# Eight-core attention and ternary FFN layer: projections in groups of four, weight preparation moved behind them

## What was changed

Every list of projections that is spread over the groups of a unit goes out four at a time where it went out two at a time, so half as many groups have some, and the items that were third and fourth stand earlier. The steps of the weight preparation, which were one a group (units 0 to 6) or one or two a group (units 8 to 14), are now one in every fifth group and, on ScalarE and VectorE, 1 step behind the evacuation of each V projection and 2 (before unit 7) or 3 (from unit 8) behind that of each K or Q projection. SyncE and GpSimd, which have no evacuation, take the same number of steps at the end of the group. In the first half the steps begin in unit 1, where they began in unit 0 at group 8. The final calls that run each generator to its end stay where they were.

```diff
     def spread(u, lst, lo, hi):
-        for i in range(0, len(lst), 2):
-            at[(u, lo + i * (hi - lo) // len(lst))] += lst[i:i + 2]
+        for i in range(0, len(lst), 4):
+            at[(u, lo + i * (hi - lo) // len(lst))] += lst[i:i + 4]
...
     if (u, g) == (6, 11) or (u, g) == (NU - 2, 19):
         return 10 ** 6
-    if u < 7:
-        return 1 if (0, 8) <= (u, g) < (6, 11) else 0
-    return (1 if g % 4 == 3 else 2) if 8 <= u < NU - 1 else 0
+    return 1 if g % 5 == 4 and (0 < u < 6 or 8 <= u < NU - 1) else 0
+
+
+def item_steps(u, item):
+
+    if 0 < u < 7 and (u < 6 or item[0] != "v") or 8 <= u < NU - 1:
+        return 1 if item[0] == "v" else 2 if u < 7 else 3
+    return 0
+
+
+def all_steps(u, g):
+    return prep_steps(u, g) + sum(item_steps(u, item) for item in PROJ[(u, g)])
...
# SyncE
-                pump(gens[u // 8], prep_steps(u, g))
+                pump(gens[u // 8], all_steps(u, g))
...
# ScalarE
                     if i < len(PROJ[(u, g)]):
                         evacuate(PROJ[(u, g)][i], 7 - i % 2)
+                        pump(gens[u // 8], item_steps(u, PROJ[(u, g)][i]))
...
# VectorE
                     if i < len(PROJ[(u, g)]):
                         low(PROJ[(u, g)][i], 7 - i % 2)
+                        pump(gens[u // 8], item_steps(u, PROJ[(u, g)][i]))
...
# GpSimd
-                pump(gens[u // 8], prep_steps(u, g))
+                pump(gens[u // 8], all_steps(u, g))
```

## The computation

```python
# x: [16, 2048, 1024]; 16 heads of 64; inner size 4096
q, k, v = x @ Wq, x @ Wk, x @ Wv                      # per head
scores = 0.125 * einsum('bqhd,bkhd->bhqk', q, k) - 50.0 * causal
o = einsum('bhqk,bkhd->bqhd', softmax(scores), v) @ Wr
x = layernorm(x + o)

def weight_quant(w):                                  # needs the mean of all of w first
    scale = 1.0 / clip(mean(abs(w)), 1e-05)
    return clip(round(w * scale), -1.0, 1.0) / scale  # -1, 0, 1
# act_quant: rows of x to 8-bit integers
h = silu(act_quant(x) @ weight_quant(w_gate).T) * (act_quant(x) @ weight_quant(w_up).T)
x = layernorm(x + act_quant(h) @ weight_quant(w_down).T)
```

## Where the time went without the edit

| | us |
|---|---|
| median of 3 runs | 3791.1 |
| the runs | 3790.67, 3791.1, 4038.34 |
| the profiled execution | 3789.29 |
| its span, slowest core | 3787.8 (cores: 3780.2 to 3787.8) |
| TensorE matmul busy | 3739.2 (99%) |
| VectorE busy | 2399.5 (63%) |
| ScalarE busy | 1413.9 (37%) |
| GpSimd busy | 262.7 (7%) |
| one VectorE addition of exponentials (line 916), x512 | 1.27 each |
| one ScalarE exponential of two heads (line 840), x448 | 1.11 each |

### Profiler output for the unedited kernel

One profiled execution on the slowest core, in us unless ns is written; L12 is line 12 of the kernel. 1 busy time (PEld: TensorE's weight loads), 2 busy tenths in 40 slices (PEclk: granted clock), 3 DMA queues, 4 the chain that ended last, 5 costly groups with the idle time before them and its releaser, 6 DMA issues.

```text
span 3787.8 us, 59515 instructions; the slowest of 8 cores (3780.2 to 3787.8 us)
## 1 busy us (share of the span) xinstructions
PE 3739.2 (99%) x21248; PEld 1686.8 (45%) x21248; DVE 2399.5 (63%) x3374; ACT 1413.9 (37%) x1970; POOL 262.7 (7%) x228
## 2 busy tenths in 40 slices
PE   7999999999999999999999999999999999999999
PEld 4445444444444444444443344444444444444444
DVE  4444577675655578747876766666666665666665
ACT  4454444444545634465444522222222222211111
POOL 0000011110000022201221100000000000000000
PEclk9999999999999999999999999999999999999999
DMA  9222233331372456545562444445444444465453
GB/s 206 74 83 86 64 89 91 83 87 33 81 147 78 129 121 150 127 145 121 124 132 60 135 114 108 114 119 114 120 113 111 116 118 123 109 161 195 172 171 130
DMA packets 635090, 440.44 MB, mean 116 GB/s; under 512 B 512176, under 2 KB 574128, under 8 KB 625968
## 3 DMA queue, kind: packets, MB, share of 16 engines
q1 hardware_dynamic: 634800, 436.65, 45.2%
HBM read 250.97 MB, written 101.71 MB: 93 GB/s over the span
## 4 chain that ended last, share of the span: by engine, by line
PE 95%; DVE 1%; DMA 1%; issue 1%; ACT 1%; SPq 0%; another core or an unknown queue 0%; DVEq 0%; ACTq 0%
PE psum L1237 23%; PE psum L687 18%; PE psum L731 15%; PE psum L706 11%; PE psum L1251 9%; PE psum L670 9%; PE psum L1220 8%; PE psum L743 1%; PE psum L1204 1%; PE psum L716 0%; DMA hqb<-hqT_sc 0%; DVE acc L916 0%; DMA xs<-x 0%; DMA wst<-Wq 0%; DMA hqT<-hq 0%
## 5 line engine op out<-in xcount | busy, mean ns | idle before, releaser
L916 DVE TENSOR_TENSOR acc<-acc,p 128x1024 f32<-128x1024 f32 x512 | 650.2, 1270 | 320.7 <-ACT p L840 219.7
L731 PE MATMUL psum<-p,vbuf 128*64 128x512 f32 x2560 | 619.6, 605 | 1.4 <-DVE rs L926 1.4
L840 ACT ACTIVATE p<-psum,negC 128x1024 f32<-128x1024 f32 x448 | 478.2, 1111 | 157.8 <-PE psum L706 109.8
L1323 ACT ACTIVATE gts<-psum,columns 128x512 f32<-128x512 f32 x256 | 175.9, 687 | 834.6 <-PE psum L1237 829.9
L1237 PE MATMUL psum<-wu,xqT 128*128 128x512 fp8e4 x2048 | 483.8, 379 | 0.2 <-DVE h L1477 0.2
L1237 PE MATMUL psum<-wg,xqT 128*128 128x512 fp8e4 x2048 | 483.8, 379 | 0.0
L706 PE MATMUL psum<-q,k 64*128 64x512 bf16 x3840 | 478.4, 378 | 1.9 <-ACT p L847 1.6
L1477 DVE TENSOR_TENSOR h<-psum,gts 128x512 f32<-128x512 f32 x256 | 176.7, 690 | 339.1 <-PE psum L1237 334.2
L670 PE MATMUL psum<-wv,XT 128*128 128x256 bf16 x3072 | 354.8, 275 | 25.4 <-DMA XT<-xl 14.5
L687 PE MATMUL psum<-XT,wk 128*128 128x512 bf16 x1536 | 342.6, 379 | 4.1 <-DVE wk L883 4.1
L670 PEld LDWEIGHTS psum<-wv,XT 128*128 128x128 bf16 x3072 | 299.2, 99 | 104.3 <-issue 58.1
(11 more groups left out here) (116 smaller groups left out, 3054.3 us busy)
## 6 DMA issues: line engine op xcount, KB each, us to landing
pw<-Wg SPq DMA_DIRECT2D x64, 512.0 KB, 3.9
pw<-Wu SPq DMA_DIRECT2D x64, 512.0 KB, 4.3
pw<-Wd SPq DMA_DIRECT2D x64, 512.0 KB, 4.3
hqT_sc<-hqT SPq DMA_DIRECT2D x32, 1024.0 KB, 5.0
xs<-x SPq DMA_DIRECT2D x32, 512.0 KB, 4.8
z<-x SPq DMA_DIRECT2D x32, 512.0 KB, 6.7
y_sc<-z SPq DMA_DIRECT2D x32, 512.0 KB, 3.1
hqa<-hqT_sc SPq DMA_DIRECT2D x16, 1024.0 KB, 6.9
```

Of the source, the lines that this page charges most:

```text
L731: ins = eng.matmul(k.bank[4 + n % 2][hp, :], vbuf[(u // 2) % 2][:, col:col + 64], ring[T % RING][:, h * 512:(h + 1) * 512], start=kc == 0, ...
L840: eng.activation(ring[T % RING], both, AF.Exp, bias=k.negC, scale=0.125).then_inc(t["exp"], 1)
L916: eng.tensor_tensor(a, a, ring[T % RING], ALU.add).then_inc(t["acc"], 1)
L1323: eng.activation(gts[:, (ot % 2) * 512:(ot % 2 + 1) * 512], k.bank[2 * (ot % 2)], AF.Silu, scale=cg[:, i:i + 1]).then_inc(t["silu"], 1)
```

## Expected

The prediction took TensorE to bound the attention stage with unchanged work; up to 5.5 us of relief against up to 8 us for more plain groups gave +2 us net, so 3793 us, range 3779 to 3815.

## On the chip

Run time went up by 1.8%.

The changed kernel is slower: it took 3858.9 and 3862.47 us, a ratio of 1.0184 to the kernel before (95% interval 1.014 to 1.0228), some 70 us more. Either kernel has executions in which the cores of a die run at a lowered clock and take longer (in the profiled one here cores 4 to 7, at 0.83), and all times are of runs without that, all readings of the changed kernel of its core 3 where no other is named. The span of this core is 3854.7 us against 3787.8 us of the slowest core before, 66.9 us more, at a mean granted clock of 0.990 against 0.997.

A forecast was written before the change was run, and what follows sets the result against it.

The forecast's parts named there:

- The path: Attention stage: TensorE sets the time, busy 197.45 of 200 us at worst; no matmul removed, so its sum stays.
- The relief of up to 5.5 us: Plain groups: preparation steps move from there to the projections, worth at most the 5.5 us TensorE idles over 80 to 1930 us.
- The banks: Bursts of four projections: two PSUM banks suffice, with 2.6 to 5.3 us between against about 1.4 us for copy and subtraction.
- The rounding pass: K/Q bursts: transpose and cast take about 5 us, a tile is asked every 3.5 us; buffers and slack absorb most.
- up to 8 us for longer plain groups: Attention stage: four to six more plain groups in each of 14 units cost up to 8 us if their gap stays.
- The terms of the sum: Attention stage: up to 5.5 us of relief against up to 8 us for more plain groups, taken as +2 us net.
- The 0.12 us that a plain group was charged: Scores in a plain group take 1.52 us, against 1.40 us in groups that follow a projection.
- The alternative that the forecast priced at 3838 us: Second half: preparation lag reaches TensorE in some ten bursts at 3 to 5 us, plus 8 us; slower by over 2%: 0.03.

## Afterwards

### Why the prediction was wrong, by its steps

The forecast was 3793 us, with a range of 3779 to 3815 us, and the kernel took some 3861 us. The main cause: steps of the weight preparation now stand in the instruction streams of ScalarE and VectorE behind each projection, three for each K or Q in units 8 to 14, faster than the transfers they wait for can be delivered. The engines stand in those waits ahead of the exponentials and additions that TensorE needs, and TensorE waited 37.3 us for exponentials where it had waited 1.8 us. With two steps for three, and the missing ones in plain groups, the loss went from 1.84% to 0.71% of the kernel before. Most of the other part is a V weight slice that comes too late once the projections are grouped by four: split one group earlier besides, the ratio was 1.0015 (0.9977 to 1.0053). The chance of 0.96 for a time within 2% of the kernel before came true, but at 1.84% by luck and not by the reasoning behind it.

- **The path.** The forecast said that TensorE sets the time, and that the change leaves its work as it is. That held: a K or Q projection still takes 5.29 us, a V projection 2.62 us and a plain group 3.38 us. With no idle time to win and a saturated engine, any wait brought in counts in full, and 47.6 of the 66.9 us on the core that was read are new TensorE idle time. The relief of up to 5.5 us that was set against the costs did not show: idle time rose in every part of the stage.
- **The banks.** The forecast let two PSUM banks serve four projections without a wait, since evacuation takes 1.4 us and a whole projection lies between. In the changed kernel no projection waits for its bank. But that is so only because the steps were moved out of the plain groups: with the grouping alone the kernel lost 3.0%, and TensorE waited 44.8 us on one core for VectorE's low halves. The two parts of the change are not additive: grouping alone 3.0%, steps alone about 1.5%, both 1.84%.
- **The rounding pass: the step that failed.** The forecast named the right mechanism, about 5 us for transpose and cast against a tile asked for every 3.5 us, and then held that double buffers and the slack of one projection should absorb most of it: its sum had up to 8 us for longer plain groups against 5.5 us of relief, 2 us net, and nothing for this lag. They do not. The cycle measured 4.41 us, shorter than feared, and VectorE still stood 34.3 us in it and began the next group's additions some 13 us after TensorE had finished a burst. The slack protects the bank of the next projection; it does not protect the exponentials and additions behind the burst. With the cast done twice, a tile took 5.85 us, VectorE waited 55.9 us and the kernel took some 50 to 60 us longer.
- **The averaging pass: left out.** One step there is one 512 KB load, and 3 steps ask for one every 1.76 us where the loads came in every 2.2 us (eleven steps of ScalarE begin between 1199.3 and 1221.0 us, nine of them when their load has landed, at 245 to 262 GB/s from 1200 to 1220 us). Whether the rate of the transfers or the three buffers set these 2.2 us was not separated. ScalarE waited 28.1 us, and a gap of 7.0 us opened behind one burst. With loads cut to a quarter the idle time in these stretches fell from 26.8 us to 8.2 us, while the rounding stretch kept its 11 us.
- **The V slice: left out.** Taking the projections of two groups into one leaves three plain groups ahead of the V projections where a pair of projections, over 10 us of TensorE time, used to stand between. VectorE reaches the slice's low half after the additions and four reciprocals of 0.9 us; TensorE waited 16.8 us in five waits. With the grouping alone it waited 15.5 us and with two steps for three 15.6 us, so most of it goes with the grouping. But the steps can make the slice late by themselves: with them alone, in groups of two, the wait was 17.3 us, 10.9 of it in one wait behind VectorE's wait for transposes.
- **The clock: left out.** The forecast counted a gap once. In the 7.0 us gap the granted clock fell to 0.50, that is 1.2 GHz; it was 0.53 over the 10 us from 1220 us on, and the products with V that take 1.87 us took 3.49 us. The mean granted clock fell from 0.997 to 0.990. The 66.9 us hold some 19 us beyond idle time, and an estimate from the rows agrees roughly: TensorE's busy time times the missing share of the clock, in slices of 2 us from 80 to 2130 us, adds up to 25 us, and to nothing in the kernel before.
- **The terms of the sum.** The 0.12 us that a plain group was charged is not settled: plain groups still show 3.27 and 3.39 us side by side. All that groups of four cost besides is bounded by the kernel with two steps and early slices, -0.2% to +0.5% of the kernel before; its runs lie some 10 us above most of those of the kernel before. The alternative that the forecast priced at 3838 us, lag that reaches TensorE in ten bursts, was the right one and too cheap by 20 us, for it lacked the averaging pass, the slice and the clock.

Still open: whether the rounding pass could keep three steps with a second buffer for the transposed tile. It needs another 2 KB a partition, and was not tried.

### What to carry to other kernels

Before moving a side job's steps next to the main work, divide the time of the slot by the number of steps, and hold it against the slowest serial chain of a step, transfers included: 1.76 us against 2.2 us and 3.5 us against 4.41 us were small shortfalls, and both reached the bottleneck through the streams of engines that were far from full (VectorE busy 63%, ScalarE 37%). Hold it against the engine's own work in the slot as well: with the grouping alone VectorE had some 4.6 us of it in groups of 3.39 us, and the kernel lost 3.0%. Buffers cover a shortfall only for what stands ahead of the wait; ask what stands behind it in the same stream. And when two parts of a change are judged, run each alone: here one of them hid the other's fault.

### What the runs showed of the hardware that was not expected

VectorE's last rounding operation (line 277, f32 to bf16) took 694 ns in the median in the kernel before and 1334 ns after, at the same size; 38 us more in all. VectorE and GpSimd, 1505 to 1511 us:

```profile
1505.27 1.54 DVE L277 TENSOR_SCALAR pter<-pw 128x1024 bf16<-128x1024 f32 x1 [1.43 <-DMA pterT<-pter]
...
1509.68 1.54 DVE L277 TENSOR_SCALAR pter<-pw 128x1024 bf16<-128x1024 f32 x1 [0.81 <-DMA pterT<-pter]
```

```profile
1505.22 1.04 POOL L293 CAST pter<-pterT 128x1024 fp8e4<-128x1024 bf16 x1 [3.40 <-DMA pterT<-pter]
1509.64 1.04 POOL L293 CAST pter<-pterT 128x1024 fp8e4<-128x1024 bf16 x1 [3.37 <-DMA pterT<-pter]
```

The landing of one transpose releases both, so that they start within 0.05 us of each other, and VectorE's operation takes 0.85 us longer, most of the cast's 1.04 us. Within such a burst this costs little, as VectorE waits again behind it (0.81 us); only the last one puts off the additions by 0.85 us. What it costs the kernel was not measured by itself. The Trainium skill, "SBUF — State Buffer", section "SBUF: two separate sides", states that VectorE in some modes and GpSimd take one pair of ports in turn for a whole instruction; the trace agrees, with 1.54 us where the operation takes 0.69 alone. With the grouping alone the first rounding operation (line 268), 0.74 us otherwise, took 1.53 and 1.55 us, begun 0.5 and 0.03 us behind a cast. With two steps behind a projection, where VectorE seldom waits for the transpose, the median is 695 ns again.
